# 1x1 mix as 64x64 products, and the 7x7 attention inputs of two tiles in lane halves

**Trace summary.** The page is one execution under the profiler, slowest core; times in us unless marked ns, Lnnn a source line. Parts: engine busy times, 40 slices in busy tenths (PEclk is TensorE's granted clock), DMA queues, the critical chain, the costliest instruction groups (busy, mean ns, idle before and its releaser), DMA issues.

```text
span 839.7 us, 18289 instructions; the slowest of 8 cores (822.4 to 839.7 us)
## 1 busy us (share of the span) xinstructions
PE 693.1 (83%) x7372; PEld 302.9 (36%) x7372; DVE 627.3 (75%) x894; ACT 344.6 (41%) x440; POOL 257.1 (31%) x157
## 2 busy tenths in 40 slices
PE   0000088899999999999999999789999998999992
PEld 0000034444444444444444444223444443444441
DVE  5488995999999999999999999684534534444532
ACT  0000013366666666666666666562223322222221
POOL 0001630246666665666566656300000000000000
PEclk9999999999999999999999999899999999999997
DMA  8999940468999989999999998720879889677467
GB/s 253 320 327 335 332 153 16 125 186 227 279 278 273 274 239 284 274 265 289 269 282 274 272 284 206 191 80 3 253 231 312 244 273 279 186 235 176 111 136 168
DMA packets 77559, 192.98 MB, mean 230 GB/s; under 512 B 12056, under 2 KB 16408, under 8 KB 77476
## 3 DMA queue, kind: packets, MB, share of 16 engines
q1 hardware_dynamic: 69812, 187.39, 77.4%
q10 hardware_dynamic: 7664, 4.42, 1.9%
HBM read 133.52 MB, written 58.25 MB: 228 GB/s over the span
## 4 chain that ended last, share of the span: by engine, by line
PE 72%; DMA 11%; DVE 9%; issue 3%; ACT 2%; SPq 2%; POOLq 0%; POOL 0%; DVEq 0%; ACTq 0%
PE ps L754 27%; PE ps L667 12%; PE ps L685 12%; PE ps L713 12%; DMA xt<-x_dram 8%; PE ps L677 6%; DVE bnx L899 2%; PE ps L636 2%; DMA im<-pooled_scratch 2%; DVE mixed L1069 1%; SPq L350 1%; DMA mixed<-pooled_scratch 1%; DVE prod L978 1%; PE ps L695 1%; DVE mixed L903 1%
## 5 line engine op out<-in xcount | busy, mean ns | idle before, releaser
L507 POOL TENSOR_TENSOR xt<-xt,mixed 128x1024 f32<-128x1024 f32 x57 | 161.8, 2839 | 142.7 <-DVE hmax L859 135.6
L667 PE MATMUL ps<-xt,mix_s 128*128 128x512 f32 x256 | 126.3, 616 | 1.2 <-ACT mixed L576 1.2
L754 PE MATMUL ps<-xt,c_in 32*64 32x510 f32 (+1 forms) x2048 | 120.2, 591 | 7.7 <-DVE mixed L1069 3.7
L713 PE MATMUL ps<-im,att_s 112*32 112x512 f32 x992 | 121.6, 609 | 5.4 <-DMA im<-pooled_scratch 4.3
L685 PE MATMUL ps<-prod,mix_s 128*128 128x512 f32 x256 | 121.2, 596 | 3.3 <-DVE prod L978 3.2
L576 ACT ACTIVATE mixed<-ps,px 128x1024 f32<-128x1024 f32 x64 | 71.5, 1117 | 120.3 <-PE ps L685 120.3
L636 PE MATMUL ps<-zeros,ident 128*128 128x512 f32 x52 | 25.4, 634 | 107.9 <-DVE bnx L899 107.8
L899 DVE BATCH_NORM_STATS2 bnx<-xt 128x6 f32<-128x512 f32 x128 | 80.4, 682 | 28.3 <-DMA xt<-x_dram 27.8
L626 ACT ACTIVATE mixed<-ps 128x1024 f32<-128x1024 f32 x32 | 38.6, 1207 | 135.6 <-PE ps L754 135.2
L978 DVE SCALAR_TENSOR_TENSOR prod<-xt,px,ps 128x1024 f32<-128x1024 f32 x64 | 81.5, 1274 | 10.1 <-ACT ps L586 10.1
L456 POOL TENSOR_TENSOR vsum<-xt 128x512 f32<-128x512 f32 x59 | 75.8, 1285 | 38.9 <-DVE hmax L859 38.9
(11 more groups left out here) (126 smaller groups left out, 668.6 us busy)
## 6 DMA issues: line engine op xcount, KB each, us to landing
im<-pooled_scratch SPq DMA_DIRECT2D x248, 224.0 KB, 7.2
xt<-x_dram SPq DMA_DIRECT2D x103, 512.0 KB, 17.2
out_dram<-mixed SPq DMA_DIRECT2D x64, 512.0 KB, 6.8
y_scratch<-xt SPq DMA_DIRECT2D x39, 512.0 KB, 11.4
xt<-y_scratch SPq DMA_DIRECT2D x39, 512.0 KB, 7.2
pooled_scratch<-zeros ACTq DMA_DIRECT2D x8, 260.0 KB
pooled_scratch<-statT ACTq DMA_DIRECT2D x64, 32.0 KB, 7.4
mixed<-pooled_scratch SPq DMA_DIRECT2D x4, 224.0 KB, 5.1
```

The costliest lines, as they stand in the source:

```text
L507: pool.tensor_tensor(*y_terms(n), ALU.add).then_inc(y_done, 1)
L667: pe.matmul(mix_banks(n)[:, r, :], mix_s[:, 1, :], xt[:, slot, r * W:(r + 1) * W], start=True, stop=False)
L713: last = pe.matmul(att_banks(n)[s * C:(s + 1) * C, r, :], att_s[0:TAPS, r, :], im_rows(n, s), start=True, stop=True)
L754: return pe.matmul(ps[out_lanes, bank, :].rearrange("p (t j) -> p t j", t=2)[:, :, to], weights, operand(kind, tile, 2, row, lanes, at), s ...
```

**Starting point.**

| what | value |
|---|---|
| time, median of 3 runs | 844.69 us |
| the profiled execution: span of the slowest core (core 7) | 839.7 us |
| spans of the eight cores | 822.4 to 839.7 us |
| TensorE busy, share of the span | 693.1 us, 83% |
| VectorE busy | 627.3 us, 75% |
| ScalarE busy | 344.6 us, 41% |
| GpSimd busy | 257.1 us, 31% |
| moved by DMA | 192.98 MB |
| granted TensorE clock, mean of core 7 | 0.987 |

**Computes.**

```python
x = _rec_inputs()                                  # (8, 32, 512, 512) float32
# layer 0, on xn = group_norm(x)
m, a = max and mean of xn over 2x2 pixels
gate = sigmoid((m + a) * mlp_w + 2.0 * mlp_b)
product = xn * gate                                # gate spread to the 2x2 pixels
out = conv1x1(concatenate([product, xn], axis=1), conv_w) + conv_b     # "mixed"
cm, ca = max(out, axis=1), mean(out, axis=1)       # over the 32 channels
att = conv7x7(concatenate([cm, ca], axis=1), convout_w) + convout_b    # 2 planes in, 32 channels out
x = x + sigmoid(att) * out
# layer 1
x = x + conv3x3(group_norm(x), weight) + bias
```

**Change tried.** The 1x1 mix, so far four products of 128x128 by 512 columns per tile, becomes eight of 64x64 by 512 columns: each half h of the input lanes goes to each half c of the output lanes, for one of the two rows. The second row then stands with its lane halves swapped in PSUM, and ScalarE evicts it with two activations of 64 lanes that cross the halves, after one of 128x512 for the first row. The attention inputs hold 4 horizontal shifts (and 4 more columns) instead of 7, so one tile takes 64 lanes and two tiles share a buffer; the 7x7 product of a step covers one row of both tiles of a pair, in two parts (shifts 0 to 3, and 4 to 6 by an offset of 4 columns). The multiply of a step follows it, one row of two tiles. The lags, the rings and the pace of loads change with it: attention is one step later, the residual add two, and the last eight adds run on VectorE instead of seven.

```diff
@@ -31,17 +31,20 @@
 K7 = 7
-TAPS_ROW = 2 * K7
 IM_ROWS = K7 + 1
-TAPS = TAPS_8 = IM_ROWS * TAPS_ROW
+SHIFTS = 4
+PARTS = 2
+TAPS = IM_ROWS * 2 * SHIFTS
+TAPS_8 = IM_ROWS * 2 * K7
+IMW = W + (PARTS - 1) * SHIFTS
 SROW = W + K7 + 1
 SH = H + K7 - 1
 XRING = 26
-MRING = 10
-IMRING = 3
+MRING = 12
+IMRING = 2
 QUADS = TILES // 4
 VRING = 12
...
@@ -53,15 +56,16 @@
 STORED = TILES - RESIDENT
 LAG_TR = 1
 LAG_STAT = 2
-LAG_ATT = 7
+RAMP = 7
+LAG_ATT = 8
 LAG_SIG = LAG_ATT + 1
 LAG_MULT = LAG_ATT + 1
-LAG_ADD = LAG_ATT + 2
+LAG_ADD = LAG_ATT + 3
 STEPS = TILES + LAG_ADD
 PART_N = TILES * N
-LAG_STORE = 7
-LAG_LOAD = 10
-PACE = 5, 4
+LAG_STORE = 9
+LAG_LOAD = 12
+PACE = 6, 5
 LAST_ATTS = TILES - 7
 LANDING = [*range(RESIDENT, TILES), *range(RESIDENT)]
...
@@ -71,7 +75,7 @@
 AGG_FIRST = TILES - 22
-LATE_ADDS = tuple(range(TILES - 7, TILES))
+LATE_ADDS = tuple(range(TILES - 8, TILES))
...
@@ -179,7 +184,9 @@
         py = sb("py", [P, 16])
         idle = sb("idle", [P, 2])
         xt = sb("xt", [P, XRING, N])
-        mixed = sb("mixed", [P, MRING, N])
+        arena = sb("arena", [P, MRING * N + IMRING * SUB * IMW])
+        mixed = arena[:, 0:MRING * N].rearrange("p (m n) -> p m n", m=MRING)
+        im = arena[:, MRING * N:].rearrange("p (i s w) -> p i s w", i=IMRING, s=SUB)
         hmax = sb("hmax", [P, 2, HW2])
         hsum = sb("hsum", [P, HW2])
         vsum = sb("vsum", [P, 2, W])
...
@@ -298,7 +304,7 @@
         def taps(k, s):
-            return bass.AP(pooled_d.tensor, (k * ROWS + 2 * s) * 2 * SROW, [[SROW, 2 * IM_ROWS], [1, K7], [1, W]])
+            return bass.AP(pooled_d.tensor, (k * ROWS + 2 * s) * 2 * SROW, [[SROW, 2 * IM_ROWS], [1, SHIFTS], [1, IMW]])
         def store_pooled(eng, n):
             eng.dma_start(pooled_rows(n), statT[:, n % 3, :]).then_inc(pooled_out[n % 3], 16)
...
@@ -320,13 +324,10 @@
         def im_slot(n):
-            return n % IMRING if n < TILES - 2 else IMRING + n - TILES + 2
-        def im_rows(n, s):
-            if n < TILES - 2:
-                return im[0:TAPS, n % IMRING, s, :]
-            spare = prod if n == TILES - 1 else mixed[:, SPARE:SPARE + 2, :]
-            return spare[0:TAPS, s // 2, s % 2 * W:(s % 2 + 1) * W]
+            return n // 2 % IMRING
+        def im_lanes(n):
+            return slice(n % 2 * TAPS, n % 2 * TAPS + TAPS)
         def garg(n):
             return garg_early[:, n, :] if n < EARLY else hmax[:, n % 2, :]
...
@@ -351,8 +352,17 @@
             sp.wait_ge(zeros_set, 3)
-            for r in range(2):
-                sp.dma_start(att_w[r * TAPS_ROW:r * TAPS_ROW + K7 * TAPS_ROW, r, :], att_wt[:, :]).then_inc(att_w_in, 16)
+            for tile in range(2):
+                for r in range(2):
+                    at = TAPS * tile + 2 * SHIFTS * r
+                    sp.dma_start(att_w[at:at + 2 * K7 * SHIFTS, r, 0, :],
+                                 bass.AP(att_wt.tensor, 0, [[K7 * C, 2 * K7], [C, SHIFTS], [1, C]])).then_inc(att_w_in, 16)
+                    for e in range(K7 - SHIFTS):
+                        sp.dma_start(att_w[at + e:at + 2 * K7 * SHIFTS:SHIFTS, r, 1, :],
+                                     bass.AP(att_wt.tensor, (SHIFTS + e) * C, [[K7 * C, 2 * K7], [1, C]]))\
+                            .then_inc(att_w_in, 16)
+                sp.dma_start(tapscale[TAPS * tile:TAPS * tile + TAPS, :],
+                             bass.AP(chscale_c.tensor, 0, [[K7, 2 * IM_ROWS], [0, SHIFTS], [1, 1]])).then_inc(att_w_in, 16)
             sp.dma_start(c3b[:, :], bass.AP(c3_b.tensor, 0, [[0, SUB], [1, C], [1, 1]])).then_inc(late_in, 16)
             for s in range(SUB):
                 sp.dma_start(centre[s * C:(s + 1) * C, :], ident_c[0:C, 0:C]).then_inc(late_in, 16)
...
@@ -363,19 +373,14 @@
                 slot = im_slot(n)
-                if n == TILES - 1:
-                    sp.wait_ge(mix_done, TILES)
-                elif n == TILES - 2:
-                    sp.wait_ge(sq_done, TILES - 8)
-                elif n >= IMRING:
-                    sp.wait_ge(att_done, n - IMRING + 1)
+                if n // 2 >= IMRING:
+                    sp.wait_ge(att_done, 2 * (n // 2 - IMRING) + 2)
                 for s in range(SUB):
                     tile = min(n + s // 2, TILES - 1)
                     if s % 2 == 0:
                         sp.wait_ge(pooled_out[tile % 3], 16 * (tile // 3 + 1))
-                    sp.dma_start(im_rows(n, s), taps(n, s)).then_inc(im_in[slot], 16)
+                    sp.dma_start(im[im_lanes(n), slot, s, :], taps(n, s)).then_inc(im_in[slot], 16)
             def store_y(n):
                 slot = n % XRING
...
@@ -503,7 +508,7 @@
                     if n >= 1:
                         wait_y(pool, n - 1)
-                    pool.wait_ge(gated, n + 1)
+                    pool.wait_ge(gated, n // 2 * 2 + 2)
                     pool.tensor_tensor(*y_terms(n), ALU.add).then_inc(y_done, 1)
                 if step + 1 < TILES:
                     rows_sum(step + 1)
...
@@ -573,8 +578,12 @@
                     if n >= MRING:
                         wait_y(act, n - MRING)
                         act.wait_ge(sq_done, n - MRING + 1)
-                    act.activation(mixed[:, n % MRING, :], mix_banks(n).rearrange("p a n -> p (a n)"),
+                    act.activation(mixed[:, n % MRING, 0:W], mix_banks(n)[:, 0, :],
                                    ACT.Identity, bias=px[:, 9:10]).then_inc(mixed_done, 1)
+                    for c in range(2):
+                        lanes = slice(64 * c, 64 * c + 64)
+                        act.activation(mixed[64 - 64 * c:128 - 64 * c, n % MRING, W:N], mix_banks(n)[lanes, 1, :],
+                                       ACT.Identity, bias=px[lanes, 9:10]).then_inc(mixed_done, 1)
                 n = step
                 if n < TILES:
...
@@ -652,6 +661,12 @@
             pe.wait_ge(agg_ready[0], 3)
             pe.matmul(ps_parx[:, 2:3], mix_s[:, 1, :], px[:, 4:5], start=True, stop=True).then_inc(par_mm[0], 1)
+            def mix_half(n, part, h, c, rows):
+                lanes, r = slice(64 * h, 64 * h + 64), (h + c) % 2
+                return pe.matmul(mix_banks(n)[64 * c:64 * c + 64, r, :], mix_s[lanes, part, lanes],
+                                 rows[lanes, r * W:(r + 1) * W], start=part == 1, stop=part == 0)
             for step in range(STEPS):
                 n = step
                 if n < TILES:
...
@@ -660,20 +675,20 @@
                     pe.wait_ge(x_in[slot], x_count(n))
-                    before = n if n >= LAG_ATT else n - 1
+                    before = n if n >= RAMP else n - 1
                     if before >= 1:
-                        pe.wait_ge(mixed_done, before)
-                    for r in range(2):
-                        pe.matmul(mix_banks(n)[:, r, :], mix_s[:, 1, :], xt[:, slot, r * W:(r + 1) * W],
-                                  start=True, stop=False)
+                        pe.wait_ge(mixed_done, 3 * before)
+                    for h in range(2):
+                        for c in range(2):
+                            mix_half(n, 1, h, c, xt[:, slot, :])
                 n = step - LAG_TR
                 if 0 <= n < TILES:
-                    pe.wait_ge(mixed_done, n + 1)
                     if n >= 1:
                         pe.wait_ge(stat_done, n)
                     for b in range(2 * CH):
+                        if b % CH == 0:
+                            pe.wait_ge(mixed_done, 3 * n + (1 if b == 0 else 3))
                         last = pe.transpose(ps_tr[:, b // CH, b % CH * P:b % CH * P + P],
                                             mixed[:, n % MRING, b * P:(b + 1) * P], ident[:, :])
                     last.then_inc(tr_done, 1)
...
@@ -705,13 +720,16 @@
                         pe.wait_ge(gated, n - 1)
                     elif n == LAST_ATTS:
-                        pe.wait_ge(mixed_done, TILES)
+                        pe.wait_ge(mixed_done, 3 * TILES)
                     elif n >= 1:
                         pe.wait_ge(gated, n)
-                    for r in range(2):
+                    for part in range(PARTS):
                         for s in range(SUB):
-                            last = pe.matmul(att_banks(n)[s * C:(s + 1) * C, r, :], att_s[0:TAPS, r, :],
-                                             im_rows(n, s), start=True, stop=True)
+                            for tile in range(2):
+                                lanes = im_lanes(tile)
+                                last = pe.matmul(att_banks(n)[s * C:(s + 1) * C, tile, :], att_s[lanes, n % 2, part, :],
+                                                 im[lanes, slot, s, part * SHIFTS:part * SHIFTS + W],
+                                                 start=part == 0, stop=part == PARTS - 1)
                     last.then_inc(att_done, 1)
...
@@ -983,10 +1001,11 @@
                 if 0 <= n < TILES:
                     dve.wait_ge(sig_done, n + 1)
-                    dve.wait_ge(tr_done, n + 1)
```

(42 more changed lines are left out.)

**Forecast.** TensorE and VectorE were both taken to bound the step, with only TensorE relieved. From 844.7 us, 4 us came off for stage 2's steps and 1 for the drain: 839.7, say 840 us, range 831 to 852.

**Outcome.** Slower: a run takes 0.99% more time than it did.

The change made the kernel slower: the ratio to the kernel before is 1.0099, with a 95% interval of 1.005 to 1.0148 (medians 850.1 us against 848.2 us, four runs of each). Forecast were 840 us against 844.7, a ratio of 0.994.

A forecast was written before the change was run, and what follows sets the result against it.

The forecast's parts named there:

- The bound of the steady stretch: Steady stretch: TensorE and VectorE both bound the step, VectorE keeps every operation; at most 1.1 us per 70 back, 4 us taken.
- The visible part: Steady step: the multiply, starting at 313.12, waits a little for ScalarE's sigmoid, ending at 313.09; an earlier mix eviction loosens this.
- The price of the four quadrants: 1x1 mix on TensorE: falls from 3.87 us a step to about 1.94 if the four 64x64 quadrants run side by side.
- TensorE's step: TensorE's need per step after the change: about 4.6 us, with the attention product staying at 1.92 us.
- The split eviction: Mix eviction on ScalarE: one of 1.118 us becomes three, adding an estimated 0.7 us, which ScalarE, busy 45.23 of 70, can carry.
- a clock like the drain's 0.93: TensorE's granted clock: one lowered to 0.93 would hardly show, with TensorE no longer the bound.
- The rival named for a slower kernel: Two pair buffers: loads 0.3 us late in each of 64 steps give 859 us; slower by over 1% had chance 0.14.
- The drain: End of stage 2: smaller loads may give 2 us, pairs wait and an extra add costs 1.2; taken as 1 us better.
- smaller loads: Drain: the last attention product waited for its inputs until 551.88; smaller loads may give 2 us back.
- The range and the chances: Whole kernel: 831 to 852 us; faster by over 1% 0.30, within 1% 0.56, slower by over 1% 0.14.

**Why the prediction was wrong.**

The prediction was 840 us, a gain of 0.6%; measured was a ratio of 1.0099 (1.005 to 1.0148), a loss. Stage 2 is read in three stretches, cut at the gated products, one of which VectorE makes for each tile: the ramp (the first to the 15th), the steady stretch (49 steps, to the 64th) and the drain (from there to the bias of layer 1). The main cause, stated outright: the gain in the steady stretch (3.6 us) came as forecast, but the two ends of stage 2 lost 10.5 us: the ramp 4.7, as TensorE, relieved of half its mix, idled there and was granted half its clock in stretches, and the drain 5.8, as the attention product of tile 56 came late and pairs finish later. The prediction had given the ramp no term and the drain the wrong sign.

**The bound of the steady stretch: right.** The prediction said that TensorE and VectorE both bound the step and that only TensorE is relieved, so at most 1.1 us per 70 come back. VectorE was busy 68.86 of 70 us before and after, TensorE 70.00 and then 58.76; the step went from 6.47 to 6.40 us, 3.6 us over 49 steps where 4 over all of stage 2 were taken. The visible part was the one named, a multiply that waits a little for ScalarE's sigmoid: before it started 0.03 us after the sigmoid's end and 1.25 us after VectorE's gated product, now 0.20 and 1.19 us. With the mix changed alone the step is 6.40 us and the multiply as free (0.20), with the attention in pairs alone 6.49 and 0.03: the gain is the mix's.

**The price of the four quadrants: a little off.** Said was 1.94 us a step if they run side by side; measured 2.20, eight instructions of about 0.6 us in 1.09. TensorE's step was set at about 4.6 us and took 58.76 / 70 of 6.40, 5.37; as VectorE is the bound, this cost nothing. The Trainium skill, "TensorE: Matmul & The Clock Gate", section "Part 3: Packing small matmuls — row/col tiling", says that products in different tiles of the array run concurrently; the trace agrees, the 1.09 us stand against the 1.88 to 1.98 us of four instructions of 128x128.

**The split eviction: under-sized, and looked for in the wrong stretch.** The prediction added 0.7 us to ScalarE's 1.118 and found that ScalarE can carry it. In the steady stretch that held: ScalarE was busy 58.46 of 70 us and no step was longer. The split cost 0.99 us (2.10 against 1.11), and in the ramp it lies in the chain from one gated product to the next, which there is longer than VectorE's work: 5.18 us a step before, 5.44 after, since the shorter mix product (1.09 us against 1.99) gave most of it back. The Trainium skill, "ScalarE: Activation LUTs", section "What ACT_TABLE_LOAD costs", puts an activation of 128 lanes and N elements with a bias of one value a lane at about 280 ns + 0.833 N ns, which gives, as estimates, 707 ns for 512 elements and 1133 ns for 1024. The trace agrees, with 688 and 1118 ns, and 683 ns for 64 lanes: each split pays the fixed part again.

**The ramp: no term at all, and it cost 4.7 us.** The prediction counted 64 steps alike; this step failed. In the ramp there is no attention product yet, so TensorE had slack even before (49.89 busy of 55 us); the change took half its mix away and made it wait for three evictions (38.24 of 55, idle up to 2.1 us at a time). The granted clock then fell to half for single stretches, 0.88 on the mean, and the transposes and the mix in the chain took 1.97 and 1.62 us instead of 1.09. That this is the cause, and not the evictions, is shown by the kernel in which TensorE ran extra products that nobody reads in the ramp: its clock stayed at 1.00 on five of eight cores and the ramp took 81.7 us (81.7 to 82.4), the time of before, evictions and all. Among the cores of the changed kernel it goes the same way, 83.6 us with two stretches of half clock and 88.7 with five. What the longer chain costs (0.26 us a step) is given back mostly by the attention product and the multiply, which begin a step later; with the attention in pairs alone the ramp took 81.2 us.

**That a clock like the drain's 0.93 would hardly show, with TensorE no longer the bound: this step failed too.** TensorE was indeed no bound by busy time, but in the ramp its latency stands in the chain that is the bound. There the slower clock cost time although the engine was busy only 38.24 of 55 us, since its products were waited for. Relieved, the engine also idled, and here that is what lowered its clock. The rival named for a slower kernel, loads of attention inputs that come 0.3 us late in each of 64 steps, did not happen: inside the steady stretch no step waited for a load.

**The drain: forecast 1 us better, measured 5.8 us worse.** The prediction named the right pieces (a pair waits for both its tiles, buffers come free later, one more add) but priced only the add, 1.2 us, against 2 us of smaller loads. It took the product at 551.88 us for the last; that was the second to last, and the last started at 554.13. Measured, by the last attention product: to its end 32.9 us from the last gated product instead of 30.0, and from there to the bias 16.4 instead of 13.4.
- The first 2.9 us are waits. The constant that says from which tile on the last attention products take turns between two bank pairs stayed at 57 while attention moved a step later, so the product of tile 56 waited 3.57 us for the multiply of tile 55; moved to 56, the drain took 46.7 us instead of 49.3. With a place of its own for the inputs of tiles 60 and 61 it took 47.3. With both, and TensorE busy in the ramp, 44.9, and the last product ended 28.4 us after the last gated product, close to the 28.0 of the mix changed alone, which has single tiles.
- The other 3.0 us are two tiles finished together. All six kernels with pairs show 16.4 to 16.5 us, both without show 13.4. By the traces of all eight, 1.3 us of it is the second add, which the prediction had priced at 1.2. Another 1.4 us lies between VectorE's sum of the squares and the bias, 9.14 us instead of 7.74: the two small products that VectorE waits for there, which spread the mean and the variance over the channel groups, stand in TensorE's order behind products of zeros that only keep it busy. Before, the first of them was out 1.3 us before that sum; with pairs it came 0.58 us after it. The remaining 0.3 us is the last sigmoid, which starts later behind a square. This is read from the traces; no run moved the products of zeros or split the finish.

**The range and the chances.** Smaller transfers were worth nothing: the DMA engines went from 0.96 to 0.75 busy in the steady stretch at no gain. What stays open: with ramp and drain repaired, the stretch from the first gated product to the bias took 440.2 us, 2.9 less than before, and the timed ratio was still 1.0063 (1.0019 to 1.0107), though the five shortest executions of that kernel and the 19 shortest of the kernel before have medians only 0.2% apart. The profile of that kernel has its stage 3 at 267.8 us against 265.5, and the study has no run that tells whether it is an effect of the change or the spread of single cores.

**What to carry to other kernels.**

When a stage has two engines at their limit and a change relieves one, price the stage's ends apart from its middle: filling and draining are chains of latencies, in which the relieved engine's idle time can lower its clock and so lengthen the chain. Look at the granted clock in a window of the fill, not only at the mean of the span; filling the gaps with products that nobody reads is a cheap test. After shifting a lag, go through every constant that was tuned to the old one, and count what a larger unit of work, here a pair, leaves to be done after the last input has come. Look also at where products that only keep an engine busy stand in its order: after a change of timing they can hold up a product that is needed.

**What the runs showed of the hardware.**

In the profiled executions TensorE was granted 2.4 GHz or half of it, 1.2 GHz. It fell to the lower one in the ramp of the changed kernel although no single idle time there was longer than 2.1 us, and it stayed at the upper one in the steady stretch of that kernel, where the engine also idled in every step, at most 0.7 us at a time. The Trainium skill, "TensorE: Matmul & The Clock Gate", section "Part 1: The HAM clock gate (the "warmup" mystery)", describes the gate as throttled by default and released by activity; the run with extra products agrees, 1.00 against 0.88.

An eviction of 64 lanes that writes to the other 64 takes 683 ns and one of 128 lanes 688 ns for 512 elements: here ScalarE's time went by the elements in a lane, and neither half the lanes nor the crossing changed it by more than 5 ns.
